# A hyperbolic transformer block with a recurrent front: ScalarE's and TensorE's order in the projection rounds, the operations at a root, and where two chains of small operations are woven in

**Trace summary.** One profiled execution on the slowest core, in us unless ns is written; L12 is line 12 of the kernel. 1 busy time (PEld: TensorE's weight loads), 2 busy tenths in 40 slices (PEclk: granted clock), 3 DMA queues, 4 the chain that ended last, 5 costly groups with the idle time before them and its releaser, 6 DMA issues.

```text
span 467.7 us, 11206 instructions
## 1 busy us (share of the span) xinstructions
PE 300.5 (64%) x4161; PEld 207.9 (44%) x4161; DVE 337.2 (72%) x1136; ACT 256.4 (55%) x576; POOL 139.3 (30%) x132
## 2 busy tenths in 40 slices
PE   5798999777064555647999896530017977898300
PEld 4454555463032444535767675430014655676300
DVE  0038589898999797763656555989987867687884
ACT  1222333223266857767999984754244566657734
POOL 2000719281546636640000002411010246462400
PEclk9788666557577888765999999965557999899855
DMA  4538210000100111110222342100000000000033
GB/s 113 139 91 201 75 45 2 1 1 1 26 25 1 27 25 25 38 39 23 66 75 70 103 124 84 38 1 0 1 0 0 2 1 1 1 1 0 1 91 90
DMA packets 34978, 19.27 MB, mean 41 GB/s; under 512 B 3473, under 2 KB 34098, under 8 KB 34930
## 3 DMA queue, kind: packets, MB, share of 16 engines
q1 hardware_dynamic: 34592, 18.49, 15.4%
q10 hardware_dynamic: 338, 0.15, 0.1%
HBM read 11.98 MB, written 6.65 MB: 40 GB/s over the span
## 4 chain that ended last, share of the span: by engine, by line
issue 29%; DVE 23%; PE 15%; POOL 13%; SPq 7%; DMA 6%; ACT 5%; DVEq 0%; ACTq 0%; POOLq 0%
PE ps L1762 6%; DMA Vb<-v_scratch 4%; PE ps L1772 2%; DMA x_st<-in_x_dram 2%; POOL QK L682 2%; ACT X L896 2%; PE ps L1749 2%; SPq L507 2%; POOL Pb L682 1%; POOL UP L662 1%; DVE R L1342 1%; PE ps L1581 1%; POOL X L631 1%; POOL QK L731 1%; POOL QK L726 1%
## 5 line engine op out<-in xcount | busy, mean ns | idle before, releaser
L861 ACT ACTIVATE Pb<-ps 128x1024 f32<-128x1024 f32 x64 | 61.9, 1022 | 6.2 <-PE ps L1749 5.7
L771 ACT ACTIVATE hsT<-ps 128x32 f32<-128x32 f32 x128 | 25.2, 197 | 69.0 <-PE ps L1581 69.0
L1677 PE MATMUL ps<-ident,UP 128*128 128x128 f32 x64 | 13.6, 355 | 64.6 <-issue 35.8
L1581 PE MATMUL ps<-hsT,wh_sb 128*32 128x32 f32 x1016 | 40.5, 234 | 6.1 <-ACT hsT L771 3.5
L716 POOL TENSOR_TENSOR QK<-QK,ada 128x512 f32<-128x512 f32 x8 | 11.8, 1478 | 98.8 <-DVE QK L1327 98.7
L1581 PEld LDWEIGHTS ps<-hsT,wh_sb 128*32 128x32 f32 x1016 | 24.6, 128 | 36.3 <-ACT hsT L771 34.8
L1677 PEld LDWEIGHTS ps<-ident,UP 128*128 128x128 f32 x64 | 9.6, 183 | 69.6 <-issue 44.6
L1221 DVE COPY x_st<-ps 128x512 f32<-128x512 f32 x32 | 22.1, 692 | 24.1 <-PE ps L1762 24.1
L1762 PE MATMUL ps<-Pb,Vb 128*32 128x128 f32 x1024 | 36.3, 285 | 3.9 <-DMA Vb<-v_scratch 3.3
L1700 PE MATMUL ps<-wqkv_sb,uT 128*128 128x384 f32 x64 | 30.2, 609 | 12.5 <-ACT uT L795 10.3
L1830 PEld LDWEIGHTS ps<-w_sb,Pb 128*128 128x128 f32 x256 | 31.3, 192 | 6.7 <-issue 6.7
(11 more groups left out here) (259 smaller groups left out, 814.1 us busy)
## 6 DMA issues: line engine op xcount, KB each, us to landing
v_scratch<-Vaug SPq DMA_DIRECT2D x16, 144.0 KB, 2.5
Vb<-v_scratch SPq DMA_DIRECT2D x32, 72.0 KB, 2.1
x_st<-in_x_dram SPq DMA_DIRECT2D x32, 64.0 KB, 2.4
X<-in_x_dram SPq DMA_DIRECT2D x16, 128.0 KB, 3.6
o_scratch<-ob SPq DMA_DIRECT2D x32, 64.0 KB, 2.1
out_dram<-X SPq DMA_DIRECT2D x16, 128.0 KB, 2.5
ada<-ada_scratch SPq DMA_DIRECT2D x4, 384.0 KB, 5.6
U<-o_scratch SPq DMA_DIRECT2D x8, 128.0 KB, 2.7
```

Source lines behind the costliest of these rows:

```text
L771: A.activation(hsT[par][:, s * N:(s + 1) * N], ps[:, par, s * N:(s + 1) * N], ACT.Tanh).then_inc(h_ready, 1)
L861: A.activation(Pb[par][:, 2 * hf:2 * hf + 2, :, :].rearrange("p g j q -> p (g j q)"), ps[:, bank:bank + 2, :].rearrange("p g c -> p (g c)" ...
L1581: ins = mm(ps[c:c + 32, par, s * N:(s + 1) * N], wh_sb[:, c:c + 32], rhs, start=False, stop=s == STEPS - 1, skip_group_check=True)
L1677: ins = turn(ps[:, bank, k * P:(k + 1) * P], UP[par][:, k, 0:D], ident[:, :])
```

**Starting point.**

| | before |
|---|---|
| median of 3 runs | 467.58 us (466.9 to 470.18) |
| the profiled execution's own time | 469.46 us |
| its span in the profile | 467.7 us |
| TensorE's granted clock, mean over the span | 0.78 |
| TensorE busy, matmul / weight load | 300.5 us (64%) / 207.9 us (44%) |
| VectorE / ScalarE / GpSimd busy | 337.2 us (72%) / 256.4 us (55%) / 139.3 us (30%) |
| chain that ended last, first shares | issue 29%, VectorE 23%, TensorE 15%, GpSimd 13% |

**Task.**

```python
# x: (32, 128, 128) read as 64 sequences of 64 steps; cond: (32, 128)
for t in range(64):                              # recurrent layer, added to x
    h = tanh(h @ Wh + x[:, t] @ Wx + b)
x = x + hs
ada = cond @ w_ada + b_ada                       # six rows of 128 per batch
xn = layer_norm(logmap0(x))
xm = expmap0(xn * (1 + sc_msa) + sh_msa)         # clips the norm of a row
q, k, v = (to_heads(plin(xm, w, b)) for w, b in qkv)   # 16 heads of 8; expmap0 clips by row and by head
attn = softmax(logmap0(q) @ logmap0(k).T / sqrt(8)) @ logmap0(v)
x = mobius_add(x, expmap0(g_msa * logmap0(plin(from_heads(expmap0(attn)), w_o, b_o))))
ff = plin(plin(expmap0(modulated layer_norm of x), w_f1, b_f1), w_f2, b_f2)
x = mobius_add(x, expmap0(g_mlp * logmap0(ff)))
```

**Patch.** ScalarE's list for a round is put in another order. The copy of q and k of round j moves into round j+1: the q copy ahead of round j+1's squares, the k copy behind the copy of the transposed rows. The root stands between the two lagging copies out of PSUM (d, tiles 2 and 3 of two rounds before) instead of behind both. The root's own scale now holds the factor 1/CLIP, and two VectorE operations behind it and the max ahead of it are gone. TensorE does the four products of a round together, ahead of the transposes of the round before, and its loop over rounds is written out. The first group's transposes move into the recurrent layer's last group, the gram matrix's products behind the first products, and the first product waits for fewer groups. On VectorE the clip chain of pair 1 stops after its two sums; what is left of it is woven into round 0, two links at each step, followed by the norm chain of pair 3, and round 2 weaves three links instead of two. ScalarE's extra work for the last pair moves one round later.

```diff
@@ -696,9 +696,10 @@
             pair(2)
             project(0, 0, 1)
             project(1, 1, 1)
+            project(2, 0, 2)
             for u in range(2):
                 modulate(GROUPS - 2 + u, u, u0_last, u + 1)
-            for j in range(2, GROUPS - 2):
+            for j in range(3, GROUPS - 2):
                 project(j, j % 2, j // 2 + 1)
             project(GROUPS - 2, 0)
 
@@ -773,14 +774,19 @@
             by_pairs(act, group)
 
 
-            act.wait_ge(all_w, (10 + ROWG + CHUNKS) * 16)
-            act.wait_ge(w1T_ps, 1)
-            A.activation(w1T[:, :, 0:D], ps[:, 5, :].rearrange("p (c d) -> p c d", c=CHUNKS), ACT.Copy).then_inc(w1T_copied, 1)
-            A.activation(w1T[:, :, D], b1[:, :], ACT.Copy).then_inc(w1T_copied, 1)
-            act.wait_ge(gram_ps, 1)
-            A.activation(W1G[:, 0:D], ps[:, 6, 0:D], ACT.Copy).then_inc(gram_copied, 1)
-            A.activation(W1G[:, D:D + 1], ps[:, 6, D:D + 1], ACT.Copy, scale=2.0).then_inc(gram_copied, 1)
-            A.activation(B1S[:, :], ps[:, 6, D + 1:D + 2], ACT.Copy).then_inc(gram_copied, 1)
+            def copy_w1T():
+
+                act.wait_ge(all_w, (10 + ROWG + CHUNKS) * 16)
+                act.wait_ge(w1T_ps, 1)
+                A.activation(w1T[:, :, 0:D], ps[:, 7, :].rearrange("p (c d) -> p c d", c=CHUNKS), ACT.Copy).then_inc(w1T_copied, 1)
+                A.activation(w1T[:, :, D], b1[:, :], ACT.Copy).then_inc(w1T_copied, 1)
+
+            def copy_gram():
+
+                act.wait_ge(gram_ps, 1)
+                A.activation(W1G[:, 0:D], ps[:, 6, 0:D], ACT.Copy).then_inc(gram_copied, 1)
+                A.activation(W1G[:, D:D + 1], ps[:, 6, D:D + 1], ACT.Copy, scale=2.0).then_inc(gram_copied, 1)
+                A.activation(B1S[:, :], ps[:, 6, D + 1:D + 2], ACT.Copy).then_inc(gram_copied, 1)
 
             def square_u(j, par, store, stored, summed, squared):
                 act.wait_ge(stored, j + 1)
@@ -799,32 +805,48 @@
                 act.wait_ge(d_ps, TILES * j + k + 1)
                 A.activation(*d_places(j, k), ACT.Copy).then_inc(d_copied, 1)
 
-            def project(j, par, last=False):
+            def squares_qkv(j, par):
+
                 for k in range(TILES):
                     act.wait_ge(t_done, TILES * j + k + 1)
                     if k == 0:
 
                         act.wait_ge(hs_ready, j)
                     A.activation(SQT[:, :, k, :], Tq[par][:, :, k, :], ACT.Square).then_inc(sqt_done, 1)
-                if not last:
+
+            def roots(j):
+
+                act.wait_ge(hs_ready, j + 1)
+                A.activation(HR[:, :], HS[:, :], ACT.Sqrt, scale=1.0 / CLIP ** 2).then_inc(hr_sqrt, 1)
+
+            def first_part(j, par, i):
+
+                if i:
+                    act.wait_ge(fk_ready, j + 1)
+                else:
+                    act.wait_ge(f_ready, j + 1)
+                    act.wait_ge(d_ps, nn(TILES * (j - 1)))
+                A.activation(QK12[par][i][:, :, 0, :], heads(par, i), ACT.Copy).then_inc(q1_done, 1)
+
+            def project(j, par):
+
+                if j > 0:
+                    first_part(j - 1, 1 - par, 0)
+                squares_qkv(j, par)
+                if j + 1 < GROUPS:
                     copy_uT(j + 1, 1 - par, 1 - par, uT_ps, qkv_ps, TILES * j, uT_copied)
-                lag, lag2 = (not (isinstance(j, int) and j < n) for n in (1, 2))
-                if lag2:
+                if j > 0:
+                    first_part(j - 1, 1 - par, 1)
+                else:
+                    copy_gram()
+                if j > 1:
                     copy_d(j - 2, 2)
+                roots(j)
+                if j > 1:
                     copy_d(j - 2, 3)
-                act.wait_ge(hs_ready, j + 1)
-                A.activation(HR[:, :], HS[:, :], ACT.Sqrt).then_inc(hr_sqrt, 1)
-                if lag:
+                if j > 0:
                     copy_d(j - 1, 0)
                     copy_d(j - 1, 1)
-
-                act.wait_ge(f_ready, j + 1)
-                act.wait_ge(d_ps, nn(TILES * (j - 1)))
-                for i in range(2):
-                    if i:
-                        act.wait_ge(fk_ready, j + 1)
-                    A.activation(QK12[par][i][:, :, 0, :], heads(par, i), ACT.Copy).then_inc(q1_done, 1)
-
             def centred_u(j, par):
 
                 act.wait_ge(ln_ready, GROUPS // 2)
@@ -835,14 +857,17 @@
                 ins.then_inc(u0_last, 1)
 
             copy_uT(0, 0, 0, uT_ps, qkv_ps, 0, uT_copied)
+            copy_w1T()
             for j in range(GROUPS):
-                project(j, j % 2, last=j == GROUPS - 1)
-                if j == 1:
+                project(j, j % 2)
+                if j == 2:
                     for u in range(2):
                         centred_u(GROUPS - 2 + u, u)
-                if j == 2:
+                if j == 3:
                     for u in range(2):
                         square_u(GROUPS - 2 + u, u, U1, u_stored, uss_done, squ_done)
+            for i in range(2):
+                first_part(GROUPS - 1, 1, i)
             copy_d(GROUPS - 2, 2)
             copy_d(GROUPS - 2, 3)
 
@@ -1123,8 +1148,8 @@
                 if i < GROUPS // 2 - 2:
                     copy_xT(2 * i + 4)
                 states(2 * i + 2, 0, i + 2)
-                if i:
-                    run(clip_pair(i - 1))
+                if i == 1:
+                    run(clip_pair(0))
 
             copy_xT(0)
             copy_xT(1)
@@ -1133,6 +1158,8 @@
             add_ada()
             for i in range(GROUPS // 2 - 1):
                 pair(i)
+            late_clip = clip_pair(GROUPS // 2 - 3)
+            some(late_clip, 2)
             states(GROUPS - 1, 1, GROUPS // 2)
 
 
@@ -1150,6 +1177,9 @@
                 hd.start(j)
                 for k in range(TILES):
                     dve.wait_ge(qkv_ps, TILES * j + k + 1)
+                    if k == 0 and j == 1:
+
+                        dve.wait_ge(gram_ps, 1)
                     if k == 0:
 
                         dve.wait_ge(v_ready, nn(j - 1))
@@ -1162,8 +1192,7 @@
                 dve.wait_ge(v_ready, j)
                 hs, tot = HS[:, 0:NH], HS[:, NH:]
                 yield from hd.link(V.reduce_sum(hs, SQT[:, :, :, :].rearrange("p a k (h d) -> p (a k h) d", d=HD), AX.X))
-                yield from hd.link(V.reduce_sum(tot, hs.rearrange("p (a h) -> p a h", h=H), AX.X))
-                V.tensor_scalar(HS[:, :], HS[:, :], EPS2, None, ALU.max).then_inc(hs_ready, 1)
+                V.reduce_sum(tot, hs.rearrange("p (a h) -> p a h", h=H), AX.X).then_inc(hs_ready, 1)
                 yield
                 if not (isinstance(j, int) and j == 0):
                     repeat_parts(j - 1, 1 - par)
@@ -1171,9 +1200,7 @@
 
                 dve.wait_ge(hr_sqrt, j + 1)
                 rh, rt = HR[:, 0:NH], HR[:, NH:]
-                hd.add(V.tensor_scalar(rh, rh, 1.0 / CLIP, None, ALU.mult))
-                yield from hd.link(V.tensor_scalar(rt, rt, 1.0 / CLIP, 1.0, ALU.mult, ALU.max))
-                yield from hd.link(V.tensor_scalar(rt, rt, 1.0 / BETA_UP, None, ALU.mult))
+                yield from hd.link(V.tensor_scalar(rt, rt, 1.0, 1.0 / BETA_UP, ALU.max, ALU.mult))
                 yield from hd.link(V.tensor_tensor(rh.rearrange("p (a h) -> p a h", h=H), rh.rearrange("p (a h) -> p a h", h=H),
                                             rt.unsqueeze(2).broadcast_to([P, 3 * TILES, H]), ALU.max))
                 V.reciprocal(hs, rh).then_inc(hr_ready, 1)
@@ -1188,12 +1215,16 @@
                 for _ in second:
                     some(first, each)
 
-            chain = norm_pair(GROUPS // 2 - 1)
-            weave(chain, project(0, 0), 3)
-            weave(chain, project(1, 1), 3)
-            run(chain)
-            chain = clip_pair(GROUPS // 2 - 2)
-            weave(chain, project(2, 0), 2)
+            def both(first, then):
+
+                yield from first
+                yield from then
+
+            late = both(late_clip, norm_pair(GROUPS // 2 - 1))
+            weave(late, project(0, 0), 2)
+            weave(late, project(1, 1), 3)
+            chain = both(clip_pair(GROUPS // 2 - 2), late)
+            weave(chain, project(2, 0), 3)
             run(chain)
             run(project(3, 1))
             chain = clip_pair(GROUPS // 2 - 1)
@@ -1619,9 +1650,7 @@
 
                 if c == 0:
                     pe.wait_ge(all_w, (10 + ROWG + CHUNKS) * 16)
-                if c == 0:
-                    pe.wait_ge(ada_used, 2)
-                ins = turn(ps[:, 5, c * P:(c + 1) * P], w1_sb[:, c * P:(c + 1) * P], ident[:, :])
+                ins = turn(ps[:, 7, c * P:(c + 1) * P], w1_sb[:, c * P:(c + 1) * P], ident[:, :])
                 if c == CHUNKS - 1:
                     ins.then_inc(w1T_ps, 1)
 
@@ -1654,6 +1683,16 @@
                         ada_piece(ada_at[s])
                     if last and s in x_at:
                         w1_transpose(x_at[s])
```

(48 more changed lines are left out.)

**Effect.** The kernel now needs 0.77% less time.

| | before | after |
|---|---|---|
| median | 468.5 us (465.35 to 470.18) | 464.01 us (462.38 to 466.02) |
| ratio after / before | | 0.9923, 95% interval 0.9896 to 0.995 |
| the profiled execution's own time / its span | 469.46 / 467.7 us | 462.84 / 461.1 us |
| TensorE's granted clock | 0.78 | 0.778 |
| VectorE / ScalarE / GpSimd busy | 337.2 / 256.4 / 139.3 us | 330.6 / 254.8 / 139.9 us |

The change is worth 4.5 us by the medians (the ratio says 0.8%), where 11.5 us were forecast. The medians of before differ a little between this table and the one ahead of the prediction, since more runs stand behind this one.

A forecast was written before the change was run, and what follows sets the result against it. The prediction held that no engine is full and each projection round is a ring of waits across VectorE, ScalarE and GpSimd. Its terms, 6 + 6.4 - 3 + 2, gave about 11.5 us saved: 456.0 us, range 449.5 to 462.5.

The forecast's parts named there:

- The start: Start of the projection: with the clip chain split, VectorE adds the last group's states about 6.4 us sooner.
- The woven links: Rounds 0 to 2: leftover clip-chain links come back between waiting operations, 3 us lost; new order there gains 2 us.
- The steady rounds: Five projection rounds with little woven in: 0.8 + 0.4 = 1.2 us saved in each, 6 us in all.
- squares that no longer wait for the k copy: ScalarE in each such round: without the k copy ahead, squares start some 0.8 us sooner, then held by bias additions.
- the root: ScalarE's root in each such round: moved ahead of one copy out of PSUM, it no longer ends last; 0.4 us.
- the operations taken away: Operations removed at the root, which stood in line too; set against the hold by the low halves, no net gain counted.
- the hold by GpSimd's low halves: GpSimd's low halves will now hold VectorE's repeats; set against the operations taken away, no net loss counted.
- The side it named as the danger: Woven links stretch rounds 0 to 2 by over 6.4 us, ScalarE's d copies hold squares: about 473 us; slower, chance 0.05.

**Why the forecast was right in direction and too large.**

The forecast was 456.0 us; the kernel went from 468.5 to 464.01 us, ratio 0.9923 (0.9896 to 0.995). The eight rounds of the projection, each counted from one of GpSimd's scalings of k (L667) to the next, show where the difference lies. Up to the end of round 2 the change saves 7.97 us, where 5.4 were counted. Round 3 takes 5.61 us of them back, where 1.2 us more were to be saved. Rounds 4 to 7 save 1.53 us, where 4.8 were counted.

The main cause of the small gain is round 3: ScalarE's centring and GpSimd's modulation of the last pair of groups (6 and 7) now stand there, and the round waits for both. With nearly all of that work left out, and no order changed, round 3 fell from 16.07 to 9.67 us and the kernel to 458.29 us, beside 468.8 us for the kernel before.

**The start: right.** The forecast said that VectorE would add the last group's states some 6.4 us earlier, with the clip chain out of the way. The addition moved from 105.79 to 98.97 us, and round 0, from the last tanh to GpSimd's first scaling, shortened from 22.34 to 14.71 us. With the start kept and the order and the root of before, round 0 still gained 6.67 us. With the clip chain put back ahead of the addition, and the weaving and the last pair's work of before with it, round 0 took 19.84 us: some 5 us of its gain go with the chain, 2.5 us with the rest of the change.

**The woven links: cheaper than counted.** Forecast were 3 us lost and 2 us gained back in rounds 0 to 2. Rounds 1 and 2 together went from 29.39 to 29.05 us, and round 0 gained 1.2 us more than the 6.4 us of the earlier addition. Not all of that is the links' doing, since round 2 also lost the last pair's work.

**The last pair's work: the step that failed.** The forecast counted round 3 among five rounds that gain 1.2 us each, and had no term for this work, though the diff moves it one round later on ScalarE and on GpSimd. In the kernel before it fell into round 2, 15.36 us long, in which VectorE's small links stood between the bias additions (L1157):

```profile
136.68 3.17 ACT L834 ACTIVATE U<-X,LB,LA 128x128 f32<-128x128 f32 x8
...
141.54 0.55 DVE L1157 TENSOR_TENSOR Tq<-ps,bqkv 128x384 f32<-128x384 f32 x1
...
143.00 1.19 DVE L438 SCALAR_TENSOR_TENSOR S<-S 128x8 f32<-128x8 f32 x1
```

The centring began at 136.68 us, some 5 us ahead of the last bias addition. In round 3 no links are woven, and the four bias additions take 1.94 us in one go. The work now meets the round twice. ScalarE centres for 3.18 us ahead of the q copy and the squares; with 6 of its 8 operations left out, round 3 was 2.42 us shorter. GpSimd's four modulating operations, 5.2 us, run while VectorE repeats the halves; with these left out, it was 4.22 us shorter. The sum, 6.64 us, is near the 6.40 us of both at once: each delays the same chain, one behind the other.

The work was not free in round 2 either: the link L438 took 1.19 us beside the modulation, and 0.17 us without it in the changed kernel's round 2. In the old order of ScalarE's and TensorE's lists round 2 took 15.36 us with the work and 13.36 us without it, in the new order 17.35 and 13.92 us. Rounds 2 and 3 together took 25.82 us with the work in round 2 and 27.23 us with it in round 3 in the old order, 27.33 and 29.99 us in the new one. So the move by itself seems to cost 1.4 to 2.7 us, less than the 6.4 us of the work's presence in round 3; the weaving differs between these kernels too, and none moves the work alone.

GpSimd's half shows in VectorE's own rows. Three copies and a maximum took 1.47, 1.35, 1.35 and 1.31 us beside the modulation, and 0.43, 0.30, 0.28 and 0.36 us with the modulation left out; each of the held ones ended 0.15 to 0.28 us after a GpSimd operation did. The Trainium skill, "SBUF — State Buffer", section "Who interferes with whom", says that VectorE and GpSimd share one pair of ports, that VectorE's copies in the two-port modes contend for it, as do its operations with two SBUF inputs when the GpSimd operation reads SBUF, and that the one issued later blocks until the first is done, while a reduction never contends. The trace agrees: the held operations ended behind GpSimd's, and a sum of 1536 columns took its usual 1.75 us beside the same modulation, in the kernel with the start alone.

**The two halves of the change meet there.** With the order of before and the new start, round 3 took 13.87 us, 3.41 us more than before: ScalarE had made the q and k copies before the centring, GpSimd its low halves before the modulation, and most of the modulation passed beside VectorE's wait for the squares and its sum. With the new order and the work back in round 2, round 3 took 9.98 us; with both it took 16.07 us, so in the new order the work costs this round some 6.1 us. The k copy now waits behind the centring and the squares, so the second low half ends only at 150.66 us and the modulation falls on VectorE's copies. TensorE's new order has a share in this round too: with its old order alone put back, round 3 took 15.03 us.

**The steady rounds: right mechanism for the root, wrong for the squares.** The forecast counted 1.2 us for each round: 0.8 us for squares that no longer wait for the k copy, and 0.4 us for the root, with the operations taken away set against the hold by GpSimd's low halves. Rounds 4 to 7 gained 0.66, 0.08, 0.80 and -0.01 us. In rounds 5 to 7 the part behind the squares gained more than counted: from the start of VectorE's sum to the next scaling, 6.46, 6.38 and 5.50 us became 5.01, 5.62 and 4.82 us. The part ahead of it gained nothing or lost: from the scaling to the sum, 3.92, 3.93 and 3.93 us became 5.29, 3.90 and 4.61 us. What holds the squares is the pair of copies that stands ahead. In round 6 they ended 1.38 us behind the last bias addition before (187.54 against 186.16 us) and 1.37 us behind it after (184.02 against 182.65 us). First the bias additions of before, then this round in the changed kernel:

```profile
184.22 1.94 DVE L1157 TENSOR_TENSOR Tq<-ps,bqkv 128x384 f32<-128x384 f32 x4
```

```profile
179.91 1.94 ACT L806 ACTIVATE QK<-ps 128x1024 f16<-128x1024 f16 x2 [1.32 <-PE ps L1732]
180.10 0.69 DVE L1210 TENSOR_TENSOR Tq<-Tq,HS 128x512 f32<-128x512 f32 x1
...
180.71 1.94 DVE L1187 TENSOR_TENSOR Tq<-ps,bqkv 128x384 f32<-128x384 f32 x4
...
181.74 0.63 ACT L829 ACTIVATE Pb<-Tq 128x512 f16<-128x512 f32 x1
182.26 1.76 ACT L815 ACTIVATE SQT<-Tq 128x384 f32<-128x384 f32 x4
...
185.00 0.62 ACT L829 ACTIVATE Pb<-Tq 128x512 f16<-128x512 f32 x1
...
185.70 1.16 POOL L682 TENSOR_TENSOR Pb<-Tq,Pb 128x512 f16<-128x512 f32 x1 [0.82 <-ACT Pb L829]
...
186.42 0.37 ACT L820 ACTIVATE HR<-HS 128x204 f32<-128x204 f32 x1
...
186.89 0.43 DVE L1170 COPY Pb<-Pb 128x1024 f16<-128x1024 f16 x1 [0.70 <-POOL Pb L682]
...
187.43 0.29 DVE L1172 COPY Pb<-Pb 128x512 f16<-128x512 f16 x1
```

VectorE has scaled q by 180.79 us, but ScalarE copies transposed halves (L806) until 181.85 us, so the q copy starts at 181.74 us. The root (L820, 186.42 us) is no longer last; VectorE's repeats end later, at 187.72 us, having waited 0.70 us for GpSimd's low half, which in turn waited for the k copy that was moved back (L829, 185.00 us).

Behind the late copies stands TensorE's new burst of four products, where it runs slowly. Ahead of round 5 it took 5.49 us at a granted clock of 0.50, the 1.2 GHz level, and VectorE's sum began 5.29 us behind the scaling. With the clip chain, the weaving and the last pair's work of before put back, the same four products took 2.85 us at 1.00, the 2.4 GHz level, and the sum began 3.09 us behind the scaling; with TensorE's old order alone put back it began 3.09 to 3.10 us behind it in rounds 5 to 7. That is the 0.8 us that the forecast counted. But round 5 of the one kernel and rounds 5 and 6 of the other took 9.97 us all the same: VectorE's repeats then waited 1.96 to 1.97 us for k's low half, where they had waited 0.10 and 0.70 us in the changed kernel. That half comes at the end of a chain of its own, through GpSimd's clipping, TensorE's transposes of the clipped rows, ScalarE's copy of these and the k copy. Only in round 7, where no group is left to clip and VectorE didn't wait for the low halves, did the 0.8 us come through: 7.91 us with TensorE's old order, where the kernel before took 9.42 us. The forecast named the hold by the low halves, but set it against the operations taken away alone; it also ate what earlier squares brought.

**The side it named as the danger** was the woven links and ScalarE's copies behind the root. Rounds 0 to 2 came out shorter, by 7.97 us. The copies hold the squares, as said, but that kept the steady rounds near their old length and made none of them longer. TensorE's burst was not the main reason for the small gain: with its old order alone put back, the eight rounds were 1.9 us shorter, the stretch from the last scaling to attention's first exponential 0.6 us longer, and the kernel took 463.72 us.

**What stays open.** The parts of the kernel behind the projection show 253.15 us before and 251.2 to 252.6 us in the other kernels' traces; whether the change has any share in that wasn't tried. Nor was a run that moves the last pair's work alone, or another place for it.

**What to carry to other kernels.**

When a reordering saves time at the front, ask which work it pushes into a later round, and what stands in line behind that work there: the same 3.2 us of ScalarE and 5.2 us of GpSimd added 3.4 us to round 3 in one order of ScalarE's and TensorE's lists and 6.1 us in another. Price each engine's moved work against the first operation behind it on that engine that others wait for. And an operation taken away from ahead of a critical one pays only if the rest of what stands ahead ends before the data is there, and if nothing else closes the round later: read what ends last, not what is removed.

**What the runs showed of the hardware.**

- VectorE's 16-bit copies of 512 columns take 0.28 us alone and 1.35 us when each waits for a GpSimd operation of 1.3 us, and a two-input operation of 192 columns 0.36 and 1.31 us; a reduction from SBUF beside the same operations kept its 1.75 us.
- The same four products of a round took 5.49 us in round 4 of the changed kernel at a granted clock of 0.50, the 1.2 GHz level, and 2.85 us at 1.00, the 2.4 GHz level, in round 3 with the last pair's work left out. Some 3.5 us ahead of the slow ones TensorE had stood idle for 5.43 us, until 161.26 us. The chain of waits runs through the slow products, and the round behind them took 10.30 us; the next one, behind products of 3.79 us, took 9.51 us.
- Faster products gave little to the round behind them. With the clip chain, the weaving and the last pair's work of before put back, the four products of round 4 took 2.85 us at a granted clock of 1.00. TensorE's next four transposes then came after 4.48 us of idle time, at 0.50, and took 1.11 us; in the changed kernel they came after 2.10 us, at 0.99, and took 0.66 us. Round 5 took 9.97 us there, 10.30 us in the changed kernel: 0.33 us less behind products that were 2.64 us shorter.
